# The second image's products move among the first maxima, four transfers change their queue, and the bias product changes its reader

## What was changed

The q and k products of the second image stand in steps 4 and 5 of its half slot and its value products in steps 6 and 7, among the first maxima. Their values go to banks 0 and 1, since bank 7 is by then one of the rotating banks. The waits that closed the block of products stand at the first maximum (for the group variance) and at the first scores. For the first half image alone, ScalarE issues the four transfers of the rests, behind its copy of the first image's values; SyncE keeps the other eight. ScalarE in place of VectorE reads the bias product at the start.

```diff
+SECOND_IMAGE = {4: ((0, 1), ()), 5: ((2, 3), ()), 6: ((), (0,)), 7: ((), (1,))}
...
         def values_bank(c, part):
-            return job_bank(c - 1, *VALUES[part]) if c >= PROLOGUE else misc
-
-        def prologue_image(b, half, s):
-
-            return b + 2 if half == 1 and s == 2 and 0 <= b + 2 < PROLOGUE else None
+            if c >= PROLOGUE:
+                return job_bank(c - 1, *VALUES[part])
+            return misc if c == 0 else psum[:, part, :]
+
+        def prologue_parts(b, half, s):
+
+            if half == 1 and 0 <= b + 2 < PROLOGUE:
+                if b + 2 == 0 and s == 2:
+                    return (0, 1, 2, 3), (0, 1)
+                if b + 2 == 1 and s in SECOND_IMAGE:
+                    return SECOND_IMAGE[s]
+            return (), ()
@@ sync: stack
+                    if c == 0 and half == 0 and ready is split_done:
+                        continue
@@ tensor: side_jobs
-                if prologue_image(b, half, s) is not None:
-                    pe.wait_ge(hid_ready, c + 1)
-                    at_least(pe, qk_full, c * 4)
-                    for n in range(4):
-                        qk_product(c, n)
-                    at_least(pe, gn_var, c + 1)
-                    values_of(c, 0)
-                    pe.wait_ge(v_full, c * 2 + 1)
-                    values_of(c, 1)
-                    if c == PROLOGUE - 1:
-
-                        pe.wait_ge(qk_full, c * 4 + 4)
-                        pe.wait_ge(v_full, c * 2 + 2)
+                products, parts_of_values = prologue_parts(b, half, s)
+                for n in products:
+                    if n == 0:
+                        pe.wait_ge(hid_ready, c + 1)
+                        at_least(pe, qk_full, c * 4)
+                    qk_product(c, n)
+                for part in parts_of_values:
+                    if part == 0:
+                        at_least(pe, gn_var, c + 1)
+                        at_least(pe, qk_full, c * 6)
+                    elif c == 0:
+                        pe.wait_ge(v_full, c * 2 + 1)
+                    values_of(c, part)
@@ tensor: maximum_scores
                     pe.wait_ge(stack_in, unit * (16 * STACK_DMAS) + 16 * STACK_DMAS)
+                    if unit == 0:
+                        pe.wait_ge(gn_var, PROLOGUE)
@@ tensor: scores
                     pe.wait_ge(rows_in, (NT * u + t + 1) * (16 * ROW_DMAS))
+                    if u == 0 and t == 0:
+                        pe.wait_ge(qk_full, PROLOGUE * 4)
+                        pe.wait_ge(v_full, PROLOGUE * 2)
@@ scalar
+            def stack_rests():
+
+                act.wait_ge(stacks_set, 2)
+                for count, dst, n, part in ((1, q_stack, 2, q_low), (2, k_stack, 1, k_low)):
+                    act.wait_ge(split_done, count)
+                    for j in range(2):
+                        at = ROWS * j + CH * n
+                        if dst is k_stack:
+                            to = k_stack[at:at + CH, 0, :, :]
+                        else:
+                            to = q_stack[at:at + CH, 0, :, :, :, :].rearrange("r p c t i -> r p (c t i)")
+                        act.dma_start(to.bitcast(fp32), part[32 * j:32 * j + 32, :].bitcast(fp32)).then_inc(stack_in, 16)
@@ scalar: side_jobs
-                if prologue_image(b, half, s) is not None:
-                    for n in range(4):
-                        take_qk(b + 2, n)
-                    for part in range(2):
-                        take_values(b + 2, part)
+                products, parts_of_values = prologue_parts(b, half, s)
+                for n in products:
+                    take_qk(b + 2, n)
+                for part in parts_of_values:
+                    take_values(b + 2, part)
+                if products and b + 2 == 0:
+                    stack_rests()
@@ scalar: start
             act.wait_ge(setup_done, 3)
+            act.wait_ge(bias_ready, 1)
+            nc.scalar.activation(out_bias[:, :], misc[:, 0:1], ACT.Identity,
+                                 bias=params[:, PROJ_B:PROJ_B + 1]).then_inc(bias_taken, 1)
+            act.wait_ge(bias_taken, 1)
@@ vector: start
-            dve.wait_ge(bias_ready, 1)
-            nc.vector.tensor_tensor(out=out_bias[:, :], in0=misc[:, 0:1], in1=params[:, PROJ_B:PROJ_B + 1],
-                                    op=ALU.add).then_inc(bias_taken, 1)
-            dve.wait_ge(bias_taken, 1)
```

## The computation

```python
hid = group_norm(x)                                  # 32 groups
qkv = einsum('oc,bcl->bol', qkv_w, hid) + qkv_b      # L = 1024 pixels
q, k, v = (qkv.reshape(b, 8, 3, 16, L)[:, :, i] for i in range(3))
weight = softmax(einsum('bhct,bhcs->bhts', q * s, k * s), axis=-1)
h = einsum('bhts,bhcs->bhct', weight, v)             # per head
x = x + (einsum('oc,bcl->bol', proj_w, h) + proj_b)
x = x + conv1x1(gelu(rmsnorm2d(x)), conv_w)
x = x + conv1x1(gelu(conv1x1(rmsnorm2d(x), ffn_w1)), ffn_w2)
```

## The kernel as it stood

| | |
|---|---|
| time, median of 3 runs | 1647.87 us |
| lowest and highest run | 1647.64 and 1648.03 us |
| span of the profiled execution | 1645.1 us |
| TensorE busy | 1602.1 us (97%) |
| VectorE busy | 1438.0 us (87%) |
| ScalarE busy | 1340.0 us (81%) |
| share of TensorE in the chain that ended last | 90% |

### Its profile

How to read it: one execution, slowest core, us unless ns; L and a number is a source line. 1 busy time by engine, 2 the same in 40 slices (tenths; PEclk the granted TensorE clock), 3 DMA queues, 4 the chain that set the end, 5 groups by cost and what they waited for, 6 DMA issues and landing times.

```text
span 1645.1 us, 29684 instructions
## 1 busy us (share of the span) xinstructions
PE 1602.1 (97%) x10602; PEld 676.4 (41%) x10602; DVE 1438.0 (87%) x2415; ACT 1340.0 (81%) x2478; POOL 334.2 (20%) x411
## 2 busy tenths in 40 slices
PE   4999999999999999999999999999999998899999
PEld 2433333333333333334343434343434333455555
DVE  4999999999999999999999999999999993455552
ACT  2288888888898888888888888888888887576664
POOL 3101111111111111111111111111111131321220
PEclk9699999999999999999999999999999998999999
DMA  6233333333334333333333333333333321234332
GB/s 117 32 48 60 60 60 61 60 60 60 61 60 61 60 61 60 61 60 60 60 61 60 61 60 61 47 60 48 61 47 61 47 63 29 87 113 117 100 99 73
DMA packets 58610, 105.91 MB, mean 64 GB/s; under 512 B 32864, under 2 KB 33632, under 8 KB 58464
## 3 DMA queue, kind: packets, MB, share of 16 engines
q1 hardware_dynamic: 56160, 95.64, 34.1%
q10 hardware_dynamic: 2304, 8.39, 1.3%
HBM read 34.48 MB, written 9.05 MB: 26 GB/s over the span
## 4 chain that ended last, share of the span: by engine, by line
PE 90%; DVE 5%; SPq 2%; issue 1%; DMA 1%; ACT 1%; POOL 0%; DVEq 0%; POOLq 0%; ACTq 0%
PE psum L734 30%; PE psum L718 20%; PE psum L703 17%; PE psum L847 7%; DVE maxes L1097 4%; PE psum L629 4%; PE psum L818 2%; PE psum L819 2%; PE psum L820 2%; PE psum L621 2%; PE psum L666 2%; SPq L361 2%; PE psum L855 1%; DMA q_stack<-rows 1%; PE psum L643 0%
## 5 line engine op out<-in xcount | busy, mean ns | idle before, releaser
L1097 DVE TENSOR_REDUCE maxes<-psum 128x1 f32<-128x512 f32 x2048 | 1256.4, 681 | 45.5 <-PE psum L703 39.5
L989 ACT ACTIVATE probs<-psum 128x512 f32<-128x512 f32 x2048 | 1076.0, 599 | 169.8 <-PE psum L718 156.3
L703 PE MATMUL psum<-k_stack,q_stack 62*128 62x512 f32 x2048 | 704.3, 443 | 2.3 <-DVE maxes L1097 0.9
L718 PE MATMUL psum<-q_stack,k_stack 64*128 64x512 f32 x2048 | 686.7, 436 | 3.2 <-ACT probs L989 1.5
L734 PE MATMUL psum<-probs,values 128*32 128x512 f32 (+1 forms) x5120 | 573.1, 520 | 0.0
L718 PEld LDWEIGHTS psum<-q_stack,k_stack 64*128 64x128 f32 x2048 | 330.5, 185 | 313.9 <-ACT probs L989 271.7
L703 PEld LDWEIGHTS psum<-k_stack,q_stack 62*128 62x128 f32 x2048 | 339.5, 187 | 258.5 <-DVE maxes L1097 234.0
L734 PEld LDWEIGHTS psum<-probs,values 128*32 128x32 f32 x5120 | 101.0, 108 | 194.1 <-issue 189.0
L483 POOL CAST parts<-neg_max 128x16 fp32r<-128x16 f32 x64 | 12.6, 196 | 552.9 <-DVE neg_max L1076 552.9
L847 PE MATMUL psum<-probs,first_weights 128*128 128x512 f32 x256 | 116.6, 598 | 0.9 <-DVE raw L1265 0.9
L999 ACT ACTIVATE probs<-psum,params_sb 128x512 f32<-128x512 f32 x128 | 81.9, 685 | 20.6 <-PE psum L820 14.4
(11 more groups left out here) (95 smaller groups left out, 926.2 us busy)
## 6 DMA issues: line engine op xcount, KB each, us to landing
q_stack<-q_high SPq DMA_DIRECT2D x128, 128.0 KB, 3.9
k_stack<-k_high SPq DMA_DIRECT2D x128, 128.0 KB, 5.2
values<-inv_rms_rows SPq DMA_DIRECT2D x32, 512.0 KB, 5.0
x_sb<-in_x SPq DMA_DIRECT2D x16, 512.0 KB, 7.6
q_stack<-q_low SPq DMA_DIRECT2D x64, 128.0 KB, 6.3
k_stack<-k_low SPq DMA_DIRECT2D x64, 128.0 KB, 7.0
q_stack<-rows SPq DMA_DIRECT2D x512, 2.0 KB
attn<-raw SPq DMA_DIRECT2D x128, 64.0 KB, 2.3
```

What stands on the lines that cost most here:

```text
L703: nc.tensor.matmul(bank_of(max_place[tile]), q_stack[used, place, p, chunk % 4, chunk // 4, :], k_stack[used, place, p, HALF * key_half:HA ...
L718: nc.tensor.matmul(psum[:, tile % BANKS, :], k_stack[used, place, p, 128 * chunk:128 * chunk + 128], q_stack[used, place, p, :, t, :], sta ...
L989: nc.scalar.activation(probs[:, tile % PROBS, :], psum[:, tile % BANKS, :], ACT.Exp, scale=SCALE).then_inc(probs_ready, 1)
L1097: nc.vector.tensor_reduce(maxes[:, chunk // 4, j, 4 * p + chunk % 4, key_half:key_half + 1], bank_of(max_place[max_tile(u, s, k)]), axis=A ...
```

## Measured

About level: a run takes 0.18% less time than it did.

The changed kernel took 1643.77 us (median of 17 runs, 1642.84 to 1646.61) beside 1647.75 us for the kernel before on the same chips (17 runs, 1644.18 to 1648.80). The ratio is 0.9982 with a 95% interval of 0.9975 to 0.9988, that is 3.0 us less, between 2.0 and 4.1 us; the two medians lie 4.0 us apart. The profiled execution's span is 1642.2 us in place of 1645.1 us.

What follows compares the result with a forecast made beforehand. The steady part was taken as TensorE-bound and unchanged. Gains of 2.2 us (start), 3.6 us (earlier first maxima) and 0.2 us (rests), less 2.8 us of idle VectorE, net 3.2 us: 1644.7 us, range 1642.3 to 1647.3 us.

Steps and rivals of the forecast that it cites:

- The start: Before the first products: earlier statistics (about 0.9 us) and ScalarE's first instruction off the chain (1.28 us), together 2.2 us gained.
- ScalarE's table load: At 9.00 us, ahead of a one-column copy: 1.28 us on the chain, over before the copy if ScalarE reads the bias first.
- VectorE's statistics: At the start, the first statistics wait for the bias product and its reader; with VectorE free they start about 0.9 us earlier.
- The later issue of the rests by ScalarE: Before the first stack: ScalarE issues the rests earlier, worth only 0.2 us as the DMA engines are full.
- the DMA share: Between 25 and 30 us the DMA engines are full, share 1.05, so the rests' earlier issue gets only 0.2 us.
- The moved products: At the first maxima: up to 3.6 us gained by clearing the first maximum's way, 2.8 us lost to idle VectorE.
- a clock that stays at half: Strongest adverse case: TensorE at half clock through all moved products, VectorE idles some 6 us, 1648.5 us; slower by over 0.2%: 0.05.
- from there on everything should move by the same amount: After the first maxima: the TensorE-bound steady part is left alone, so the earlier start carries through unchanged.

## Review

### Why the prediction was right in its time and not in its account

The forecast was 1644.7 us, in a range from 1642.3 to 1647.3 us; measured were 1643.77 us, and 1647.75 us for the kernel before beside it. It added up a gain of 3.2 us, all of it before 70 us, to be carried to the end unchanged. That the total came out is in part luck, as the steps below show.

The main cause of the measured gain is ScalarE as the reader of the bias product, the one part that measured faster by itself: 1644.24 us beside 1647.25 us, though at a ratio of 0.9991 the interval (0.9980 to 1.0002) reaches just past 1. With VectorE as the reader again, all else kept, the kernel took 1646.49 us beside 1643.87 us on the same chip and 1647.21 us for the kernel before, so the gain is gone. But the reader is not enough. With it kept and only the four transfers put back on SyncE, the gain is gone as well: 1646.10 us beside 1647.25 us, a ratio of 0.9997. What the new reader does at the start is shown, 1.57 us off the way to the first products. The larger share of the gain lies at the end of the kernel, in less time at half clock, and which part of the change brings that is not shown.

- The start was put at 2.2 us, made of 1.28 us for ScalarE's table load and 0.9 us for VectorE's statistics. Counted from the landing of the parameters, the first products come after 9.27 to 9.30 us in all four profiled executions with VectorE as the reader and after 7.70 to 7.71 us in all five with ScalarE, so it was 1.57 us (1.46 us by the plain times of the two first profiles, whose parameters landed 0.11 us apart). The table load did move out of the way of the first copy (10.29 to 8.83 us). The other 0.9 us was counted though it isn't on the path: the statistics do start at 5.86 us in place of 6.69 us, but TensorE waits for the bias to be taken before its mean product, and the new reader, load and all, ends at 8.10 us, so that product starts at 8.14 us in place of 8.33 us. The Trainium skill (ScalarE: Activation LUTs, "What ACT_TABLE_LOAD costs") puts the load at about 1283 ns, which the trace has to the nanosecond, and adds a drain of about 1380 ns for every switch to a different set; no such wait shows here, as the copy starts 1.29 us after the load does.
- The later issue of the rests by ScalarE was given 0.2 us for the first stack and took about 0.5 us from it. The stack's first transfer was issued 1.46 us earlier (19.17 for 20.63 us), the stack landed 0.99 us earlier, 14.56 us after that issue in place of 14.09 us. The first image's q and k products also took longer, 6.64 us for 5.88 us, which wasn't foreseen; but in the run with the products moved alone they took 6.65 us and the stack still needed only 14.15 us, so that is not by itself what held it up. In three other executions ScalarE's transfers brought the stack in 0.3 to 0.4 us sooner by the same count, so the term can go either way. The forecast argued from the DMA share, 1.05 from 25 to 30 us in the kernel before and in the changed one. The Trainium skill says as much (DMA: Bandwidth & Descriptors, "Issuing engines are not separate DMA queues"): issuing from several engines saves only the sequencer's time.
- The moved products were to free 3.6 us and cost 2.8 us. The first maximum's product ran 4.52 us earlier, 3.5 us of it theirs, and VectorE idled 2.84 us. Both terms hold in this profile, with 0.3 us more lost as the first maxima themselves ran at half clock. In the second profile of the same kernel VectorE idled 4.24 us, about halfway to the 6 us that the forecast gave for a clock that stays at half, so the 2.8 us were one outcome of several. Moved alone, the products gave a head start of 3.18 us, took back 3.08 us, and the kernel ran at 1646.99 us beside 1647.25 us.
- The step that failed is the sum and what was to follow it, "from there on everything should move by the same amount". Where 3.2 us were forecast at the first exponential, the first profile shows 1.16 us: the start and the transfers were to bring 2.4 us and brought 0.99 us, and 0.3 us went to the slow first maxima. The second profile shows 0.3 us in the other direction, and yet the spans are 2.9 and 3.4 us shorter. Most of the rest is the clock at the end: 17.1 us at half in the two stretches from 1350 to 1380 and from 1395 to 1410 us before, 13.5 and 10.5 us after. An end of the kernel at which TensorE waits and its clock falls was left out, and it supplied what the counted terms did not.

All nine traces were read at the end of the kernel. From the table load near 1355 us to the end of the span the kernel before took 289.7 us, with 17.1 us at half clock in the two stretches. The four executions with 13.5 us at half took 288.2 to 288.6 us, the one with 10.5 us took 286.4 us, the one with 15.3 us took 289.6 us, and the one with 20.4 us took 290.2 us. With 17.1 us at half again, the changed kernel with VectorE as the reader took 288.7 us, so the clock is not all of it.

How far the clock reaches is seen over many executions. Of 62 of the kernel before, 17 had a mean granted clock of 0.985 or more, and took 1643.8 us on average; the other 45 took 1647.6 us. Of 28 of the changed kernel 21 had such a clock, at 1643.5 us, and the other 7 took 1645.6 us. The averages of all differ by 2.5 us; moving 48% of the executions across a gap of 3.8 us makes 1.8 us of it, and 0.7 us are left for the work itself. This is an estimate, as the mean also counts the half clock of the first 80 us, which costs little. The Trainium skill (TensorE: Matmul & The Clock Gate, "What's actually happening") calls the activity window "free-running" and the count and length of slow matmuls run-variable. The two profiles of the changed kernel agree: their two pairs of moved products took 3.31 and 1.98 us in one and 3.78 and 2.42 us in the other.

Three things stay open. Why the changed kernel has the good end more often isn't shown. An earlier start is not what decides it: the kernel without ScalarE's transfers starts its first products as early and had such a clock in 2 of 11 executions, and the changed kernel's best end, with 10.5 us at half, came in the execution whose first exponential was late. The three parts do not add up: by the ratios the bias part alone saves 1.5 us, the moved products none, and the transfers alone cost 3.0 us, which together is a loss of some 1.5 us where 3.0 us were gained. The transfers hold up the second image's mean copy from 23.2 us (with SyncE) to 27.0 us and so change when TensorE idles, and whether that is the reason wasn't tested. And the bias and queue parts without the moved products were not run, so what the moved products are worth in company isn't known either.

### What to carry to other kernels

Before counting a wait as removed, look at who else waits for the same signal: here the work that left VectorE was still waited for by TensorE. Work moved in front of a starved engine pays only if it is short beside what the buffers hold, at the clock that will be granted then: four banks held 2.4 us of maxima, a pair of products took 2.0 us at full clock and 3.8 us at half, and even the short pair cost 0.7 us. When parts of a change are taken out one at a time, take out each: here two of them each carried the whole gain, and the first one tried would have passed for the cause. Where single executions of one kernel scatter by 4 us and more, read a gain of 1 us from the traces between fixed points of the work, in more than one profile, and the time from many runs.

### What the runs showed of the hardware that was not expected

Two executions of the same changed kernel differed by 1.4 us at the first exponential (69.7 and 71.1 us) and by 2.2 us in the opposite direction from there to the last one (1321.7 and 1319.5 us), with granted clocks over 1350 to 1380 us of 0.83 and 0.94. The changed kernel with six extra products of weights by weights, put where TensorE was idle, had a mean granted clock of 0.986 or more in all of 11 executions, and its time, 1643.63 us, was no better than 1643.87 us without them. In its one profile the clock was 0.93 over the first 50 us, for 0.86 and 0.83 in the two of the changed kernel, while the stretches near the end had the same 13.5 us at half as the first of these. TensorE's clock cost little in the head, where VectorE was busy for 29.9 of the 30 us from 50 to 80 us.

The recorded clock does not explain every slow stretch. From 15 to 20 us it reads 1.00 in all nine profiles, and yet the weight loads of the first image's products took 0.34 us each, as at half clock later, and then 0.19 us; in the changed kernel none of the eight was fast, in the kernel before the last two were.
